# Retention as two written-out pipelines: features beside scores, and values and gates kept in DRAM between them

### What is the reference?

```python
latent = jax.nn.silu(rmsnorm(x, ln_w) @ Wc)                 # 64 wide
q, k, v = jnp.split(latent @ Wqkv, 3, axis=-1)              # 4 heads of 32 each
q_f = jax.nn.elu(rope(rmsnorm(q, qn_w))) + 1.0
k_f = jax.nn.elu(rope(rmsnorm(k, kn_w))) + 1.0
gate = ...                                                  # of latent @ Wreso, per token and head
kv_input = jnp.einsum('blhd,blhe->blhde', k_f, v) * gate * dt
kv_states = jnp.cumsum(kv_input / safe_z, axis=1) * df      # df = decay_rate ** position, safe_z = df + 1e-8
z_states = jnp.cumsum(k_f * dt / safe_z, axis=1) * df
out_num = jnp.einsum('blhd,blhde->blhe', q_f, kv_states)
den = jnp.clip(jnp.sum(q_f * z_states, -1), 1e-5, None)
return rmsnorm(out_num / den, mem_w) @ Wp * jax.nn.silu(latent @ Wg)
```

### What was edited?

The three blocks become two, and the loops are written out. In the first, each tile's product is made in two parts (queries and keys; values, output gates and gate parameters). Values and output gates are written to DRAM per batch, and the sums of squares of queries and keys are taken there as well. In the second block, features of a batch are made while earlier pairs of tiles are scored; values and gates are read back from DRAM. Scores are made per head, from the 32 rows that the head occupies, with no block-diagonal tile. The states of a batch are sums of products over its earlier tiles. A turn takes two tiles. The query's decay is no longer multiplied in; the key's scale goes into the values, and the floor of the denominator is divided by the decay. The core of the diff:

```diff
...
-                    dve.wait_ge(used, b - ring + 2)
+                    dve.wait_ge(used, b - ring)
...
-        qkv = sb("qkv", [P, G, 2 * D + H0 * V1])
-        gate_out = sb("gate_out", [P, G, D])
...
+        qk = sb("qk", [P, G, 2 * D])
...
+        rows_dram = nc.dram_tensor("values_gates", [B, P, TB * 2 * D], F32).ap()
...
+                    for b in range(B):
+                        sp.wait_ge(vg_kept, TB * (b + 1))
+                        sp.dma_start(rows_dram[b], vg[:, b % 2].rearrange("p i d -> p (i d)")).then_inc(spilled[b % 2], 16)
+                    for s in range(2):
+                        sp.wait_ge(spilled[s], 16 * (B // 2))
...
+                    def square_sums(b):
+                        dve.wait_ge(qk_copied, 2 * (b + 1))
+                        part = qk[:, b * TB:(b + 1) * TB, :].rearrange("p i d -> p (i d)")
+                        own = square[:, b * TB * 2 * H0:(b + 1) * TB * 2 * H0]
+                        steps.then(dve.tensor_tensor(squares[:], part, part, ALU.mult))
+                        steps.then(dve.tensor_reduce(own, squares[:].rearrange("p (g d) -> p g d", d=DH0), X, ALU.add))
+                        steps.mark(dve.tensor_scalar(own, own, 1.0 / DH0, RMS_EPS, ALU.mult, ALU.add))
+                    between = {1: rates, 2: exponents, 3: scales, 4: tables}
+                    def after(b):
+                        if b in between:
+                            between[b]()
+                        if b >= 4:
+                            square_sums(b - 4)
...
+                    def keep(b, t):
+                        n = 2 * b + t
+                        act.wait_ge(qk_ready, n + 1)
+                        act.activation(qk[:, 2 * n:2 * n + 2, :].rearrange("p i d -> p (i d)"), psQK[:, n % 2, :], ACT.Copy).then_inc(qk_copied, 1)
+                        if b > 1 and t == 0:
+                            act.wait_ge(spilled[b % 2], 16 * (b // 2))
+                        for g in (2 * n, 2 * n + 1):
+                            act.wait_ge(vg_ready, g + 1)
+                            act.activation(vg[:, b % 2, g % TB, 0:D], psVG[:, g % 2, 0:D], ACT.Copy)
+                            act.activation(params[:, g].rearrange("p h c -> p (h c)"), psVG[:, g % 2, 2 * D:2 * D + 4 * H0], ACT.Copy)
+                            act.activation(vg[:, b % 2, g % TB, D:2 * D], psVG[:, g % 2, D:2 * D], ACT.Silu).then_inc(vg_kept, 1)
...
+                    act.wait_ge(s_const, 16 * 11)
+                    act.activation(rate[:, 0, :], hd[:], ACT.Sigmoid).then_inc(decay_acts, 1)
+                    act.wait_ge(decay_steps, 2)
+                    act.activation(rate[:, 0, :], rate[:, 2, :], ACT.Ln).then_inc(decay_acts, 1)
+                    act.wait_ge(decay_steps, 5)
+                    act.activation(decay[:], cld[:, 0], ACT.Exp).then_inc(decay_acts, 1)
+                    act.activation(floor[:].rearrange("p i h -> p (i h)"), cld[:, 1], ACT.Exp, scale=-1.0).then_inc(decay_acts, 1)
...
+                        for g in (2 * n, 2 * n + 1):
+                            lat = latT[:, b % 2, (g % TB) * P:(g % TB + 1) * P]
+                            mm = pe.matmul(psQK[:, n % 2, (g % 2) * 2 * D:(g % 2 + 1) * 2 * D], lat, wall[:, 0:2 * D],
+                                           start=True, stop=True, skip_group_check=True)
+                            if g % 2 == 1:
+                                mm.then_inc(qk_ready, 1)
+                            if g > 1:
+                                pe.wait_ge(vg_kept, g - 1)
+                            pe.matmul(psVG[:, g % 2, 0:2 * D + 4 * H0], lat, wall[:, 2 * D:QKV + D], start=True, stop=True).then_inc(vg_ready, 1)
...
+                    for k in range(B + 2):
+                        if k < B:
+                            turn_rows(k)
+                        if k >= 2:
+                            project(k - 2, 0)
+                        if 1 <= k <= B:
+                            latent(k - 1)
+                        if k >= 2:
+                            project(k - 2, 1)
...
+                    swap_halves(0)
+                    for k in range(HALVES + 4):
+                        if 0 <= k - 4:
+                            add_rows(k - 4)
+                        if k % 2 == 1 and (k + 1) // 2 < B:
+                            swap_halves((k + 1) // 2)
+                        if 0 <= k - 3 < HALVES:
+                            scale_gate(k - 3)
...
+                    def exponential(b):
+                        act.wait_ge(rotated, b + 1)
+                        if b > 0:
+                            act.wait_ge(features_ready, b)
+                        act.activation(low[:], turn[:], ACT.Relu, scale=-1.0).then_inc(lowered, 1)
+                        act.wait_ge(lowered, b + 1)
+                        act.activation(low[:], low[:], ACT.Exp, scale=-1.0).then_inc(exped, 1)
...
+                    act.activation(square[:], square[:], ACT.Sqrt).then_inc(root_acts, 1)
+                    act.activation(params[:], params[:], ACT.Sigmoid).then_inc(gate_acts, 1)
+                    act.wait_ge(gate_steps, 3)
+                    act.activation(dph[:], dph[:], ACT.Sin, bias=half_pi[:, 0:1], scale=-float(np.pi)).then_inc(gate_acts, 1)
+                    act.wait_ge(gate_steps, 6)
+                    act.activation(gate[:], gate[:], ACT.Sigmoid).then_inc(gate_acts, 1)
+                    for k in range(HALVES + 3):
+                        if 0 <= k - 2 < HALVES:
+                            copy_turned(k - 2)
+                        if k % 2 == 0 and k // 2 < B:
+                            exponential(k // 2)
+                        if 0 <= k - 3 < HALVES:
+                            copy_o(k - 3)
...
+                    def rotate(b):
+                        if b > 0:
+                            dve.wait_ge(features_ready, b)
+                        steps.then(dve.tensor_tensor(turn[:], rows_of(b), turn_c[:].rearrange("p i j h d -> p (i j h d)"), ALU.mult))
+                        dve.wait_ge(swapped, 2 * (b + 1))
+                        dve.tensor_tensor(turn[:], turn[:], swap[:], ALU.add).then_inc(added, 1)
+                        dve.wait_ge(added, b + 1)
+                        by_head = turn[:].rearrange("p (g d) -> p g d", d=DH0)
+                        dve.tensor_tensor(by_head, by_head, square[:, b * CHUNK:(b + 1) * CHUNK, None].to_broadcast([P, CHUNK, DH0]), ALU.mult).then_inc(rotated, 1)
+                    def finish_features(b):
+                        s = b % 2
+                        dve.wait_ge(rows_in[s], 16 * (b // 2 + 1))
+                        if b > 1:
+                            dve.wait_ge(acc_ready, 2 * (b - 1))
+                        dve.tensor_tensor(values[:, s].rearrange("p i h e -> p (i h) e")[:, :, 0:DH0], vg[:, s, :, 0:D].rearrange("p i (h d) -> p i h d", h=H0),
+                                          gate[:, b * TB:(b + 1) * TB, :, None].to_broadcast([P, TB, H0, DH0]), ALU.mult).then_inc(values_ready, 1)
+                        dve.wait_ge(exped, b + 1)
+                        dve.scalar_tensor_tensor(rows_of(b), turn[:], 0.0, low[:], ALU.max, ALU.add).then_inc(features_ready, 1)
...
+                        dve.tensor_tensor(probs[:, p % 2], psS[:, :, 0:2 * P].rearrange("p h (t l) -> p h t l", t=2),
+                                          K.const("causal")[:, None, None, :].to_broadcast([P, H0, 2, P]), ALU.mult).then_inc(probs_ready, 1)
...
+                    for k in range(HALVES + 4):
+                        if 0 <= k - 4:
+                            finish(k - 4)
+                        if k // 2 < B:
+                            if k % 2 == 0:
+                                rotate(k // 2)
+                                if k == 0:
+                                    last_gates()
+                            else:
+                                finish_features(k // 2)
+                        if 0 <= k - 3 < HALVES:
+                            divide(k - 3)
+                        if 0 <= k - 2 < HALVES:
+                            mask(k - 2)
+                            if k % 2 == 0:
+                                keep_states(k // 2 - 1)
...
+                    def score(p):
+                        pe.wait_ge(qkT_copied, p + 1)
+                        if p > 0:
+                            pe.wait_ge(probs_ready, p)
+                        for t in range(2):
+                            for h in range(H0):
+                                head = slice(h * DH0, (h + 1) * DH0)
+                                mm = pe.matmul(psS[:, h, t * P:(t + 1) * P], qkT[head, p % 2, 1, t, :], qkT[head, p % 2, 0, t, :],
+                                               start=True, stop=True, skip_group_check=True)
+                        mm.then_inc(scores_ready, 1)
+                    def outer_sums(b):
+                        s = b % 2
+                        pe.wait_ge(values_ready, b + 1)
+                        if b > 0:
```

(202 more changed lines are left out.)

396 lines of the change are left out of this document (106 added, 290 removed).

### What did one profiled run look like?

The page is one execution under the profiler, slowest core; times in us unless marked ns, Lnnn a source line. Parts: engine busy times, 40 slices in busy tenths (PEclk is TensorE's granted clock), DMA queues, the critical chain, the costliest instruction groups (busy, mean ns, idle before and its releaser), DMA issues. The chain is left out here.

```text
span 2857.5 us, 49077 instructions
## 1 busy us (share of the span) xinstructions
PE 2308.8 (81%) x12375; PEld 1616.9 (57%) x12376; DVE 2043.2 (72%) x3473; ACT 1794.6 (63%) x5092; POOL 1556.8 (54%) x1661
## 2 busy tenths in 40 slices
PE   4519006776756999999999999999999999857783
PEld 2305005555654666666666666666666666657673
DVE  6811563336017999999999999999999999674554
ACT  2203213221544888888888888888888888605652
POOL 2240560001643776777777777677776777615552
PEclk8755556555886999999999999999999999958987
DMA  6310000003120000000000000000000000041114
GB/s 207 103 33 0 0 0 1 0 0 96 44 60 1 0 0 1 0 0 0 0 0 0 0 0 0 0 0 0 0 0 0 0 0 0 5 106 37 40 38 108
DMA packets 67637, 63.03 MB, mean 22 GB/s; under 512 B 20864, under 2 KB 54656, under 8 KB 67584
## 3 DMA queue, kind: packets, MB, share of 16 engines
q1 hardware_dynamic: 49008, 40.88, 5.1%
q0 software_dynamic: 8192, 16.87, 2.3%
q10 hardware_dynamic: 10384, 4.66, 0.6%
HBM read 48.71 MB, written 13.68 MB: 22 GB/s over the span
## 5 line engine op out<-in xcount | busy, mean ns | idle before, releaser
L1754 POOL TENSOR_TENSOR attend_weights<-attend_weights,attend_scales 128x512 f32<-128x512 f32 x1024 | 1047.1, 1044 | 470.2 <-DVE attend_scales L1670 470.2
L1648 DVE TENSOR_REDUCE attend_maxima<-attend_psL 128x16 fp32r<-128x1024 f32 x512 | 624.2, 1219 | 79.4 <-PE attend_psL L1570 79.4
L1664 DVE TENSOR_REDUCE attend_sums<-attend_weights 128x16 f32<-128x1024 f32 x512 | 618.6, 1208 | 0.1
L1714 ACT ACTIVATE attend_turned<-attend_psT 128x512 f32<-128x512 f32 x1024 | 555.5, 599 | 4.2 <-PE attend_psT L1589 3.8
L1589 PE MATMUL attend_psT<-consts,attend_weights 128*128 128x128 f32 x4096 | 530.5, 272 | 0.8 <-POOL attend_weights L1754 0.8
L1589 PEld LDWEIGHTS attend_psT<-consts,attend_weights 128*128 128x128 f32 x4096 | 477.1, 140 | 69.9 <-POOL attend_weights L1754 2.9
L1602 PE MATMUL attend_psA<-attend_turned,attend_chunk_values 128*64 128x512 f32 x2048 | 495.9, 605 | 0.8 <-ACT attend_turned L1714 0.8
L1708 ACT ACTIVATE attend_weights<-attend_psL,attend_maxima 128x64 f32<-128x64 f32 x2048 | 446.6, 329 | 54.0 <-DVE attend_maxima L1648 54.0
L1569 PE MATMUL attend_psL<-keys,attend_q_high 128*128 (+1 forms) x1024 | 434.5, 424 | 1.6 <-ACT attend_q_high L1693 1.6
L1570 PE MATMUL attend_psL<-keys,attend_q_low 128*128 (+1 forms) x1024 | 404.4, 395 | 0.0
L1700 ACT ACTIVATE attend_weights<-attend_psL 128x512 f32<-128x512 f32 x512 | 314.1, 613 | 0.0
(11 more groups left out here) (317 smaller groups left out, 3004.9 us busy)
## 6 DMA issues: line engine op xcount, KB each, us to landing
select_xbuf<-in_x_dram SPq DMA_DIRECT2D x16, 1024.0 KB
select_emb<-L_attn_video_embeds_dram ACTq DMA_DIRECT2D x16, 256.0 KB
moe2back_back<-result SPq DMA_DIRECT2D x8, 512.0 KB, 7.2
normed<-moe2route_normed SPq DMA_DIRECT2D x4, 520.0 KB, 8.8
moe_w<-in_L_ffn_W_dram SPq DMA_DIRECT2D x1, 2048.0 KB, 10.8
normed<-moe1route_normed SPq DMA_DIRECT2D x4, 512.0 KB, 5.1
moe1back_back<-result SPq DMA_DIRECT2D x4, 512.0 KB, 6.7
moe_w<-in_L_ffn_w_dram SPq DMA_DIRECT2D x1, 2048.0 KB, 11.8
```

The costliest lines, as they stand in the source:

```text
L1648: dve.tensor_reduce(maxima[:, both, :].rearrange("p j v -> p (j v)"), psL[:, both, :].rearrange("p j (v f) -> p (j v) f", f=FR), X, ALU.ma ...
L1664: dve.tensor_reduce(sums[:, both, :].rearrange("p j v -> p (j v)"), weights[:, both, :].rearrange("p j (v f) -> p (j v) f", f=FR), X, ALU. ...
L1714: act.activation(turned[:, parity, :, j * P:(j + 1) * P], psT[:, j % 2, :].rearrange("p (k q) -> p k q", k=SUB), ACT.Copy).then_inc(turned ...
L1754: pool.tensor_tensor(w, w, scales[:, s, :, None].to_broadcast([P, VC, FR]), ALU.mult).then_inc(normalised, 1)
```

### How long did it take before?

| what | value |
|---|---|
| time, median of 3 runs | 2764.86 us (2762.68 to 2765.0) |
| span of the profiled execution | 2857.5 us (no time of its own is recorded for it) |
| TensorE busy | 2308.8 us, 81% |
| VectorE busy | 2043.2 us, 72% |
| ScalarE busy | 1794.6 us, 63% |
| GpSimd busy | 1556.8 us, 54% |
| mean granted TensorE clock | 0.853 |

### What happened to the run time?

The kernel now needs 5.5% less time.

The time fell from 2764.93 us to 2612.12 us (2607.2 to 2613.01 in four runs), a ratio of 0.9449 with a 95% interval of 0.9435 to 0.9464. The profiled execution took 2607.2 us; its span is 2605.4 us. The kernel before takes 2761 to 2766 us in six of its nineteen executions on record and 2797 to 2808 us in the other thirteen, and the ratio rests on the six.

The account below looks back on a forecast made before the run. TensorE was to bound the new stage: 12.1 us per pair times 16 is 194 us, plus 25 us to fill and drain, 219 us for 363, with projection near 100 us. Forecast 2621 us, range 2555 to 2670.

Parts of the forecast that it names:

- Features leave the path: Features stage, 133 us: vanishes as a stage of its own; its work moves beside the scores, on VectorE, ScalarE and GpSimd.
- TensorE bounds the new stage, at 12.1 us per pair: Joined features and scores stage: TensorE sets the pace, about 10.9 us of work and 1.2 us of waiting per pair.
- The score passes: Scores on TensorE: 16 short passes per pair at 0.20 us each, 3.2 us instead of 3.9.
- the wait for the output's copy: TensorE in each pair, between the output's transpose and its projection: estimated at 1.2 us of waiting.
- Fill and drain, 25 us: Start and end of the new stage: 25 us on top of the 194 us for 16 pairs.
- The stage takes 219 us for 363: Features and scores together: 219 us in the new stage where the two old stages took 363.
- The projection stays near 100 us: Projection stage: keeps its columns and stays near 100 us; later start and DRAM spill offset by the gate chain leaving.
- The other side: New stage: in-order queues make engines wait for one another, 21.5 us per pair; stage 369 us, time 2771 us.
- the upper clock: New, denser stage: if TensorE's clock rises to its upper level, the time ends near 2550 us.

### Why the prediction held in its total and missed in its parts

**The main cause.** Against a second profile of the kernel before (2803 us), features and scores fell from 363.2 to 158.2 us, 205 us, in three parts that separate runs show (the barrier and the first gates ahead of the new stage, 6.4 us, are counted with the projection). Features became leaner: 60.7 us as a stage of their own, where the old stage took 133.6 us, 73 us. Pairs became faster: 137.8 us with no features beside them, where the old scores took 229.6 us, 92 us. And the overlap of the two is worth 40 us of trace, 36.8 us of time (2648.9 against 2612.1 us with the features made first). The old kernel gains 83 of the 92 us with one more buffer, so that ScalarE's copy, made every 7.08 us in the first profile (the prediction has 7.09), no longer waits for TensorE's sums: its scores stage then took 146.6 us, TensorE's waits for the spread queries fell from 48.2 to 15.5 us, and the granted clock went from 0.55 to 0.79 (of a full speed of 2.4 GHz, half of which is the lower level). So the end of that loop, and the clock that came with it, suffice for most of what the pairs gained; cheaper scores are not needed for it. What part the turns of two tiles have in it, no run separates. From the median of 2764.9 us the time fell by 153 us and not by 205, since about 43 us are given back in the projection (below).

**Features leave the path.** This step held: the features stage was to vanish as a stage of its own, and 113 of its 133.6 us did (73 and 40 us). The prediction did not say why the features become leaner. The old stage waited on GpSimd for roots; this is their group in the trace before (columns: shapes, count, busy us, mean ns, idle before, releaser):

```profile
L157 POOL TENSOR_TENSOR features_root<-features_square,consts 128x32 f32<-128x32 f32 x8 | 48.9, 6110 | 81.5 <-DVE features_square L716 81.5
```

48.9 us in eight calls, and VectorE waited 37.1 us for their results. After, one ScalarE square root (0.42 us) and one VectorE reciprocal (1.75 us) serve all batches, and the sums of squares are taken during the projection. No run changed the roots alone, so their share of the 73 us is not shown.

**TensorE bounds the new stage, at 12.1 us per pair.** This is the step that failed, in size and half in kind. By its sum the scores stage gains 11 us (230 to 219 us); the pairs alone gained 92. From the first output copy at 324.42 us to the sixteenth at 452.47 us a pair took 8.5 us; TensorE was busy for 109.2 us of these 128.1, 7.3 us per pair (109.2 / 15), where the sum had 10.9. Three terms were mis-sized. The score passes were priced at 0.20 us each, the rate of the full-height passes of the old sums, 3.2 us per pair, and came to 0.96 us: passes on different 32-row groups ran beside one another. At the upper clock such a group of 16 took 0.73 us and 16 full-height ones about 2.03 us, 2.8 times as much. The Trainium skill, "TensorE: Matmul & The Clock Gate", Part 3, has a speedup of 3.07 times measured for four row tiles of 512 columns. In kind the trace agrees with it. The clock was taken as the old one, near 0.5: it was 0.66, with half of the score groups at its upper level. And the wait for the output's copy, put at 1.2 us per pair, came to 0.47 us (7.6 / 16). The scores alone do not explain the gap, since with full-height scores the kernel took 2597.2 us, no more: the stage then ran at 0.90. Nor does TensorE bound all turns. In seven of the sixteen it waits for VectorE, which has features to finish before it divides: 0.3 to 3.1 us each, 11.8 us in all.

**Fill and drain, 25 us.** This about held. From the first product of the features (303.4 us) to the first turned rows of the mixture (461.6 us) it is 158.2 us; 16 turns of 8.5 us leave 22 us.

**The stage takes 219 us for 363.** It took those 158.2 us, 61 us less than predicted.

**The projection stays near 100 us.** It did, at 99.9 us to its last instruction and 106.3 us with the barrier and the first gates. But the median of 2764.9 us, from which the sum subtracts, belongs to executions in which the old projection very probably took 63 us. With its clock at 0.85 it took 63.1 us in an execution of the old kernel with one more buffer, 38 us less than at 0.50, and the executions of the kernel before lie 38 to 40 us apart, with a mean granted clock of 0.876 to 0.878 in the shorter and 0.858 to 0.866 in the longer ones where it is recorded. No profile of an execution near 2763 us was taken, so this is inferred. In twenty executions with the new projection none was 38 us below the others of its kernel, and all five profiles have it at 0.50 to 0.52. Some 43 us of the gain (63.1 to 106.3 us) is given back here. The 61 us of gain that the stage's term lacked and the 43 us that were not seen given back leave 18 us below the forecast; the phases around retention took 4 us more than in the second profile of the kernel before, and the profiled execution is 5 us below the median. So 2621 us were predicted and 2612 us measured. That the total was right is luck: two large terms were wrong, in opposite directions.

**The other side and the upper clock.** In the strongest counter-case the engines wait for one another until a pair takes 21.5 us. They do wait within a turn, but TensorE waits for VectorE's divided rows for 11.8 us in the whole stage, not for 9 us in each turn. The clock rose in part of the stage only, so the 2550 us for a full rise were not reached; at 0.90, with full-height scores, the kernel still took 2597.2 us.

### What carries over to other kernels?

Before durations are taken from a profile, compare its span with the median time; where they differ (by 93 us here), find out which stages are longer, or the sum starts from stages that the timed runs don't have. Where a stage runs at the lower clock, look first for the short wait that recurs in each turn: in the kernel before, one buffer that removed 33 us of such waits from the scores stage was worth about 80 us. It is no rule: one more buffer that closed 3.0 us of holes in the new projection left its clock at 0.52, and was worth 6 us. After an overlap, read two neighbouring turns by themselves, since the engine that ends them need not be the same.

### What did the hardware show that was not expected?

More work made the stage faster: score passes over 128 rows instead of 32 cost 33.1 us instead of 15.4, and the stage fell from 148.2 to 140.5 us, its granted clock up from 0.66 to 0.90. Why the clock rose is not shown.

The same instructions ran a projection in 63.1 us at a clock of 0.85 in one execution and in 100.9 us at 0.50 in another; in both, TensorE was busy without a hole for most of it (6.00 us of every 6 from 208 to 244 us in the first, from 208 to 280 us in the second). The Trainium skill, "TensorE: Matmul & The Clock Gate", section "Why this matters for your kernels", advises to keep TensorE busy continuously and to leave no long idle gaps between bursts of products. Here that was not enough: with its holes closed by a third buffer for the product of values and gates, TensorE was busy in the new projection for 6.00 us of every 6 from 216 to 288 us, all of it at 0.50.
